# First attention in rounds of neighbouring queries, with its projection inside, and a quantised FFN that keeps its gate

### Which function is being tuned?

```python
# L0_xattn: K = 64, DH = 16
dist = jnp.clip(idx[None, :] - idx[:, None], -kk, kk) + kk
k_bias, v_bias = pos_k[dist], pos_v[dist]
attn_1 = jnp.einsum('bnqd,bnkd->bnqk', q, k)
attn_2 = jnp.einsum('bnqd,qkd->bnqk', q, k_bias)
w = jax.nn.softmax((attn_1 + attn_2) / jnp.sqrt(jnp.float32(DH)), axis=-1)
heads = jnp.einsum('bnqk,bnkd->bnqd', w, v) + jnp.einsum('bnqk,qkd->bnqd', w, v_bias)
x = x + hidden_of(heads) @ W_fc + b_fc
# L0_ffn: act_qdq takes max(abs) of the whole tensor as its scale
x_ = act_qdq(x_)
up = act_qdq(x_ @ lpbq_dequant(w_up).T)
gate = act_qdq(x_ @ lpbq_dequant(w_gate).T)
gate = act_qdq(gate * fixed_qdq_u16(jax.nn.sigmoid(gate)))
x = x + act_qdq(gate * up) @ lpbq_dequant(w_down).T
```

### Which lines change?

In the first attention a group is now 16 heads by eight neighbouring queries. The relative tables have the embedding of one clipped end subtracted (its part goes into the biases of k and v), so that the relative products cover only the keys within the clipping distance. Content scores take both float16 parts and two heads as 96 rows of one product and write 32 rows each, four side by side; their query blocks come by DMA instead of from GpSimd. The relative values are made in halves of 64 rows, so VectorE masks and sums 256 instead of 512 columns. GpSimd does the scaling that ScalarE did, the heads are summed and projected within the rounds, and the merging stage is gone. The projections store the high and low parts of the queries apart, with the queries of the high and low parts reordered as they are evicted, and load the table ends in 16 small transfers. In the FFN the first pass makes only the gate products and ScalarE copies them to SBUF; the second pass reads them there, takes the maxima of the up products, and GpSimd multiplies gate and sigmoid.

```diff
+                    for half in range(2):
+                        for h in range(H // 2):
+                            sp.dma_start(t["pk_ends"][h * DH:(h + 1) * DH, half:half + 1],
+                                         pk_ap[2 * K * half, :].unsqueeze(1)).then_inc(w_loaded, 16)
...
-                        if biased:
-                            sp.dma_start(q0_t[:, hh, bass.ds(2 * s, 2), :],
-                                         t["q_both"][:, hh, :, :].rearrange("p (b s) e -> p b (s e)", b=2)
+                        for i in (HI, LO):
+                            sp.dma_start(q1_t[i][:, hh, bass.ds(2 * s, 2), :],
+                                         t["qs"][i][:, hh, :].rearrange("p (b s) -> p b s", b=2)
                                          ).then_inc(q_stored, 16)
-                        else:
-                            for i in (HI, LO):
-                                sp.dma_start(q1_t[i][:, hh, bass.ds(2 * s, 2), :],
-                                             t["qs"][i][:, hh, :].rearrange("p (b s) -> p b s", b=2)
-                                             ).then_inc(q_stored, 16)
                     sp.wait_ge(v_out, s + 2)
                     sp.dma_start(v_t[:, bass.ds(s * TS, TS), :], t["vo"][:, :, :]).then_inc(v_stored, 16)
...
+        def relative_attention(tables, tables_ready, w_fc_ap, b_fc_ap):
...
+            in_dmas = 1 + len(SPLIT) * 2 * 3 + 2 * IN
...
+            LAG = 7
...
+                    for k, (pq, pk) in enumerate(SPLIT):
+                        for e in range(2):
+                            rows = slice((2 * k + e) * DH, (2 * k + e + 1) * DH)
+                            for c in range(2):
+                                sp.dma_start(t["q"][bb][rows, :, 6 * c + e, :], q_t[pq][:, b, c, e]).then_inc(done, 16)
+                            sp.dma_start(t["k"][bb][rows, :, :], k_t[pk][:, b, e]).then_inc(done, 16)
+                    for part in (HI, LO):
+                        for i in range(IN):
+                            sp.dma_start(t["q2"][bb][i * DH:(i + 1) * DH, part, :, :], q2_t[part][:, b, :, i, :]
+                                         ).then_inc(done, 16)
                     sp.dma_start(t["v"][bb][:, :, :], v_t[:, b]).then_inc(done, 16)
...
+                        for r in range(IN):
+                            sp.dma_start(r_by_i[:, it * 2 + bb, :, IN - 1 - r, :], t["r"][bb][r * DH:(r + 1) * DH, :, :]
+                                         ).then_inc(r_stored[bb], 16)
+                        sp.wait_ge(r_stored[bb], it * 16 * IN + 16 * IN)
+                        sp.dma_start(t["rt"][bb][:, :, :, :].rearrange("p t i g -> p t (i g)"), r_t[:, it * 2 + bb]
+                                     ).then_inc(r_loaded[bb], 16)
...
-                        for hh in range(2):
-                            out_ = t["qd"][buf][i][:, hh * 256:(hh + 1) * 256].rearrange("p (g h i) -> p g h i", g=GC, h=8)
-                            src = t["q"][bb][:, hh, :, i].rearrange("p (i g) -> p g i", g=GN)[:, GC * c:GC * (c + 1), :]
-                            nc.gpsimd.tensor_tensor(
-                                out_, src.unsqueeze(2).broadcast_to((P, GC, 8, IN)),
-                                block[:, :].unsqueeze(1).unsqueeze(3).broadcast_to((P, GC, 8, IN)), ALU.mult)
                         out_ = t["qd2"][buf][i][:, :].rearrange("p (g h i) -> p g h i", g=GC, h=H)
-                        src = t["q2"][bb][:, :, GC * c:GC * (c + 1), i].rearrange("p h g -> p g h")
+                        src = t["q2"][bb][:, i, :, GC * c:GC * (c + 1)].rearrange("p h g -> p g h")
                         ins = nc.gpsimd.tensor_tensor(
...
+                def sum_heads(it, n):
+                    if n % NC != NC - 1:
+                        return
+                    bb = n // NC % 2
+                    pool.wait_ge(r_loaded[bb], 16 * (it + n // NB2) + 32)
+                    pool.wait_ge(h_lo, it * 2 + n // NC + 1)
+                    nc.gpsimd.tensor_tensor(
+                        t["hsum"][:, :, :].rearrange("p t (g i) -> p t g i", i=IN),
+                        t["h"][bb][:, :, :].rearrange("p t (g i) -> p t g i", i=IN),
+                        t["rt"][bb][:, :, :, :].rearrange("p t i g -> p t g i"), ALU.add).then_inc(h_sum, 1)
...
+                rounds(pool, [(0, q_blocks), (1, scale), (2, low_v), (5, sum_heads), (6, low_heads)])
...
+                    for pp in range(2):
+                        for g in range(GC):
+                            for j in range(4):
+                                by_row = t["q"][bb][:, j, 4 * pp:4 * pp + 4, :].rearrange("p h (i g) -> p (h i) g", g=GN)
+                                nc.tensor.matmul(
+                                    psum[32 * j:32 * j + 32, buf * 2 + g // 2, (g % 2) * S:(g % 2 + 1) * S],
+                                    by_row[:, :, GC * c + g],
+                                    t["k"][bb][:, 2 * j + pp, :], start=(g % 2 == 0 and pp == 0), stop=False,
+                                    tile_position=(0, 32 * j), skip_group_check=True)
+                    pe.wait_ge(qd_ready, it * NB2 + n + 1)
                     for g in range(GC):
-                        s_g = psum[:, buf * 2 + g // 2, (g % 2) * S:(g % 2 + 1) * S]
-                        if relative:
-                            off = GN - 1 - (GC * c + g)
-                            for k, (pq, pk) in enumerate(SPLIT):
-                                nc.tensor.matmul(s_g, t["qd2"][buf][pq][:, g * P:(g + 1) * P],
-                                                 tables["kw"][pk][:, off:off + S], start=(g % 2 == 0 and k == 0),
-                                                 stop=False, skip_group_check=True)
-                        else:
-                            ins = nc.tensor.matmul(s_g, t["q"][bb][:, c, g // 2, (g % 2) * P:(g % 2 + 1) * P],
-                                                   t["k"][bb][:, c, :], start=True, stop=True)
-                    if relative:
-                        for pq, pk in SPLIT:
-                            for g in range(GC):
-                                for hh in range(2):
-                                    ins = nc.tensor.matmul(
-                                        psum[hh * 64:(hh + 1) * 64, buf * 2 + g // 2, (g % 2) * S:(g % 2 + 1) * S],
-                                        t["qd"][buf][pq][:, hh * 256 + g * 64:hh * 256 + (g + 1) * 64],
-                                        t["k"][bb][pk][:, hh, :], start=False, stop=True, skip_group_check=True)
+                        q_0 = (GC * c + g) * IN
+                        first, last = max(q_0 - K, 0), min(q_0 + IN + K, S)
+                        for half, (k_0, k_1) in enumerate(((first if q_0 < S - K else P, P),
+                                                           (P, last if q_0 >= K else P))):
+                            if q_0 >= S - K and half == 1:
+                                k_1 = S
+                            if k_0 >= k_1:
+                                continue
+                            off = (GN - 1) * IN - q_0 + k_0
+                            for pq, pk in SPLIT:
+                                ins = nc.tensor.matmul(
+                                    psum[:, buf * 2 + g // 2, (g % 2) * S + k_0:(g % 2) * S + k_1],
+                                    t["qd2"][buf][pq][:, g * P:(g + 1) * P],
+                                    tables["kw"][half][pk][:, off:off + k_1 - k_0], start=False, stop=True,
+                                    skip_group_check=True)
                     ins.then_inc(s_ps, 1)
...
+                    for g in range(GC):
+                        q_0 = (GC * c + g) * IN
+                        halves = [kt for kt in range(2) if (kt == 0 and q_0 < S - K) or (kt == 1 and q_0 >= K)]
+                        for kt in halves:
+                            for k, (pv, pw) in enumerate(SPLIT):
+                                by_i = wt[pw][:, kt, g * P:(g + 1) * P].rearrange("p (h i) -> p h i", i=IN)
+                                for j in range(2):
+                                    col = (GN - 1 - (GC * c + g)) * P + 64 * j
+                                    ins = nc.tensor.matmul(
+                                        psum[64 * j:64 * j + 64, 6, P + g * 64:P + (g + 1) * 64],
+                                        tables["vw"][pv][:, kt, col:col + 64], by_i[:, :, IN - 4 - 4 * j:IN - 4 * j],
+                                        start=(kt == halves[0] and k == 0), stop=(kt == halves[-1] and k == 2),
+                                        skip_group_check=True)
+                    ins.then_inc(v_done, 1)
+                def output(it, n):
+                    if n % NC != NC - 1:
+                        return
+                    pe.wait_ge(h_lo, it * 2 + n // NC + 2)
+                    pe.wait_ge(fc_added, it * 2 + n // NC + 1)
+                    for m in range(2):
+                        o = psum[:, 7, m * D:(m + 1) * D]
```

(123 more changed lines are left out.)

875 lines of the change are left out of this document (464 added, 411 removed).

### What did one profiled run look like?

How to read it: one execution, slowest core, us unless ns; L and a number is a source line. 1 busy time by engine, 2 the same in 40 slices (tenths; PEclk the granted TensorE clock), 3 DMA queues, 4 the chain that set the end, 5 groups by cost and what they waited for, 6 DMA issues and landing times.

```text
span 2859.0 us, 71762 instructions
## 1 busy us (share of the span) xinstructions
PE 2217.9 (78%) x26079; PEld 1707.8 (60%) x26079; DVE 1791.5 (63%) x4077; ACT 1481.8 (52%) x3860; POOL 1421.2 (50%) x1373
## 2 busy tenths in 40 slices
PE   0759999999999662697668685776777559799996
PEld 0438888888888532343227443554555458799995
DVE  5537777776777527647777656887888453333355
ACT  1437778777777511006664246888888222223321
POOL 2319889888989444000160004565556217522257
PEclk9889999999999965898898787999999759999998
DMA  5441121112111244000000243122222312222223
GB/s 148 125 132 25 25 47 25 44 28 45 27 31 40 50 151 143 0 0 0 0 0 0 91 155 60 31 42 33 30 37 37 106 61 75 67 86 86 82 76 117
DMA packets 266136, 168.74 MB, mean 59 GB/s; under 512 B 100988, under 2 KB 261270, under 8 KB 265622
## 3 DMA queue, kind: packets, MB, share of 16 engines
q1 hardware_dynamic: 259734, 148.31, 20.3%
q0 software_dynamic: 6144, 16.79, 1.9%
HBM read 98.29 MB, written 66.62 MB: 58 GB/s over the span
## 4 chain that ended last, share of the span: by engine, by line
POOL 34%; PE 33%; issue 19%; DVE 7%; ACT 3%; SPq 2%; DMA 1%; DVEq 1%; POOLq 1%; ACTq 0%
POOL q_blocks L643 10%; POOL q_blocks_rel L648 8%; POOL weights L655 7%; PE psum L1752 6%; PE psum L1160 4%; PE psum L249 3%; PE psum L1764 3%; PE psum L1216 2%; POOL job_yg L1639 2%; POOL xs_dr L1630 2%; POOL xh L1647 2%; POOL ff_a L1134 2%; PE psum L761 2%; PE psum L731 2%; PE psum L720 1%
## 5 line engine op out<-in xcount | busy, mean ns | idle before, releaser
L643 POOL TENSOR_TENSOR q_blocks<-q_b,block 128x256 f16<-128x256 f16 x512 | 384.0, 772 | 181.9 <-DMA q_by_i<-q_dr 103.9
L839 ACT ACTIVATE weights_t<-psum 128x512 f16<-128x512 f32 x512 | 278.9, 594 | 236.8 <-PE psum L731 236.2
L731 PE MATMUL psum<-ident,weights 128*128 128x128 f32 x2048 | 292.7, 288 | 137.8 <-POOL weights L655 131.0
L904 DVE SCALAR_TENSOR_TENSOR weights_t<-psum,weights_t 128x512 f16<-128x512 f32 x512 | 327.9, 680 | 43.0 <-ACT weights_t L839 42.7
L731 PEld LDWEIGHTS psum<-ident,weights 128*128 128x128 f32 x2048 | 232.5, 146 | 197.4 <-DVE weights_t L904 142.4
L655 POOL TENSOR_TENSOR weights<-weights,recip 128x1024 f32<-128x1024 f32 x128 | 242.2, 1892 | 199.3 <-DVE recip L899 199.3
L648 POOL TENSOR_TENSOR q_blocks_rel<-q_by_i,block 128x512 f16<-128x512 f16 x256 | 298.9, 1168 | 0.0
L823 ACT ACTIVATE weights<-masked_scores,negmax 128x256 f32<-128x256 f32 x512 | 253.1, 502 | 21.1 <-DVE negmax L894 21.1
L881 DVE TENSOR_REDUCE negmax<-psum 128x4 f32<-128x1024 f32 x128 | 156.8, 1225 | 161.4 <-PE psum L720 161.4
L823 ACT ACTIVATE weights<-psum,negmax 128x256 f32<-128x256 f32 x512 | 235.9, 488 | 10.8 <-DVE negmax L881 10.8
L1647 POOL TENSOR_TENSOR xh<-xh,xh 128x512 f16<-128x512 f32 (+1 forms) x142 | 128.4, 914 | 206.6 <-ACT xh L1814 205.3
(11 more groups left out here) (282 smaller groups left out, 4451.8 us busy)
## 6 DMA issues: line engine op xcount, KB each, us to landing
xs_dr<-zeros SPq DMA_DIRECT2D x6, 1664.0 KB, 14.9
job_x<-xs_dr SPq DMA_DIRECT2D x39, 256.0 KB, 2.9
y_dr<-job_y SPq DMA_DIRECT2D x39, 256.0 KB, 2.1
cin<-in_ctx SPq DMA_DIRECT2D x18, 512.0 KB, 3.8
v_b<-v_dr SPq DMA_DIRECT2D x36, 256.0 KB, 3.2
v_dr<-vo SPq DMA_DIRECT2D x16, 512.0 KB, 2.9
k_dr<-k_part SPq DMA_DIRECT2D x64, 128.0 KB, 1.9
q_b<-q_dr SPq DMA_DIRECT2D x108, 64.0 KB, 3.5
```

Source lines behind the costliest of these rows:

```text
L643: nc.gpsimd.tensor_tensor(out_, src.unsqueeze(2).broadcast_to((P, GC, 8, IN)), block[:, :].unsqueeze(1).unsqueeze(3).broadcast_to((P, GC, ...
L731: ins = nc.tensor.transpose(psum[:, 4 + kt, g * P:(g + 1) * P], t["w"][n % NW][:, g, kt * P:(kt + 1) * P], ident[:, :])
L839: nc.scalar.mul(t["wt"][n % 2][HI][:, kt, :], psum[:, 4 + kt, :], A_UP).then_inc(wt_hi, 1)
L904: nc.vector.scalar_tensor_tensor(t["wt"][n % 2][LO][:, kt, :], psum[:, 4 + kt, :], A_UP, t["wt"][n % 2][HI][:, kt, :], ALU.mult, ALU.subtr ...
```

### How long did it take before?

| | us |
|---|---|
| median of three runs | 2858.44 (2857.95 to 2861.86) |
| the profiled execution | 2861.01 |
| span of its trace | 2859.0 |
| TensorE busy | 2217.9 |
| VectorE busy | 1791.5 |
| ScalarE busy | 1481.8 |
| GpSimd busy | 1421.2 |

### What was predicted before the run?

TensorE and GpSimd, in one chain, were taken to bound the first attention at 4.9 us a round; 2858 - 120 - 75 - 60 + 10 gave about 2613 us, predicted as 2610, range 2510 to 2715.

### Did it help?

Run time went up by 4.0%.

The changed kernel takes 2974.5 us (median of four runs, 2970.2 to 2979.6), the one before 2860.2 us in the same session: a ratio of 1.0395, with a 95% interval of 1.038 to 1.0411. It is slower by 114 us where 250 us less were forecast.

What follows compares the result with a forecast made beforehand.

Steps and rivals of the forecast that it cites:

- both are in one chain, so I take 4.9 us a round: First attention: TensorE near 4.5 and GpSimd near 4.6 us a round, taken as 4.9 us, 140 us saved.
- GpSimd's budget: First attention: without four block products, with scaling and sums for the projection, GpSimd stands near 4.6 us a round.
- TensorE's: First attention: relative products 145 us, content 128, relative-value 115; TensorE loses about 164 us, near 4.5 us a round.
- The loads: First attention: a batch needs 35 loads instead of 12, many of 64-byte runs; 20 us given back.
- the net 120: First attention: 140 us saved by shorter rounds, less 20 us given back for the loads.
- The strongest way to slower: First attention: stores and reloads of 50 us make a batch 65 us instead of 48, kernel about 3000; slower 0.04.
- The projections: Projections ahead of the attention: more transfers and more, shorter evictions, 10 us more.
- The merging stage: Merging stage after the first attention: nearly all of a 72 us window and its barriers vanishes, 75 us less.
- The FFN: Quantised FFN: 24 gate products fall away, 68 us, of which 8 go to copies and longer hand-overs; 60 less.

### Why was the prediction wrong?

The direction failed: 2610 us were forecast, with a range to 2715, and the kernel takes 2974.5.

**The main cause** is a ring of dependences through the engines' instruction order in the first attention. GpSimd's block products (2.25 us), the relative products (0.84), VectorE's maxima (1.22) and reciprocal (0.17) and GpSimd's scaling (1.90) follow one another once a round, 6.43 us with the hand-overs, where the round before was 5.97 us and nearly all TensorE's (busy for 724 of 758 us). With the sums and the projection at a batch's end, stretches of a lower granted clock, and six rounds of 9.6 to 11.5 us, one in sixteen, where the programmed loop turns, the mean round became 7.47 us (948.9 us over 127 rounds): the rounds last 949 us instead of 758, which is 191 us more, and this outweighs all that was saved. It is shown, not argued: with the scaling one slot later on GpSimd, all work kept, the kernel took 2787.5 us and the rounds 756; with VectorE's reciprocal put ahead of its maxima, all work kept, 2797.0 us and 767.

**The step that failed** is "both are in one chain, so I take 4.9 us a round", which made a round out of the work of two engines, 4.5 us on TensorE and 4.6 on GpSimd. It measured 7.47. GpSimd's budget held: 4.6 us a round is about 593 us in all, which is what its rows add up to (289.7, 242.5 and 61.2). TensorE's held only for what was rewritten: the relative products were put at 145 us and took 144, the content products 128 and took 155, the relative-value products 115 and took 109; but the engine was busy for 5.1 us a round (646 of 949 us), in part since its unchanged transposes took 0.175 us each instead of 0.138, at a granted clock of 0.85 instead of 0.98. No budget comes near 7.47, though. Busy times added by engine bound a round from below; they say how long it is only if each engine can run ahead of the others. Moving the scaling from ScalarE to GpSimd joined two steps of the round on one engine, with a step of VectorE between them that stood in the wrong place of its list. With the scaling back on ScalarE the kernel took 2825.5 us. The two lists were in the diff, and following one scaling back through them would have given an estimate of about 6.8 us a round from what was known before: 2.34 for two block products, 1.13 for the relative products as they were forecast, 1.23 and 0.17 for VectorE's two steps, 1.89 for the scaling. VectorE's two, in the first attention of the kernel before:

```profile
L881 DVE TENSOR_REDUCE negmax<-psum 128x4 f32<-128x1024 f32 x127 | 155.5, 1225 | 160.6 <-PE psum L720 160.6
...
L899 DVE RECIPROCAL recip<-sums 128x4 f32<-128x4 f32 x126 | 21.2, 168 | 0.0
```

**The loads** were put at 20 us given back. In the changed kernel the ring hides them: there GpSimd waits for loads only ahead of the first round. With the ring open it waits 58 us for loads and 74 us for the heads read back, in all, between the first round and the last, and the rounds come out at 756 us, no better than before, though an undisturbed one takes 4.08. So the ring is not all of the miss: without it the kernel, at 2787.5 us, is still 73 us above the forecast's upper bound, and its rounds are some 118 us longer than the 638 that the forecast implies (758 less the net 120). Of this, 26 us went when sixteen of a batch's 35 loads were left out (2768.0 us for the kernel). With the heads summed two rounds later the kernel took 2817.6 us: the wait for the heads went, and the one for the loads grew from 58 to 170 us. What paces these rounds stays open in part. The strongest way to slower was told as stores and reloads of 50 us a batch, with about 3000 us for the kernel. In the changed kernel the queue took 26.5 us in one batch (693.9 to 720.4), and this was not how the time got lost; that 2974.5 lies near 3000 is chance.

**The projections** were put at 10 us more, with more and shorter evictions, and cost 56. The evictions got longer: ScalarE's eviction of 512 columns took 2.63 us with the queries written 64 bytes apart and 0.69 us in plain order (0.84 in the kernel before), and with plain order the kernel gained 17.5 us. The Trainium skill, page "SBUF — State Buffer", section "Door 1: The DMA port swizzle", says that SBUF works in 16-byte lines and that each access which crosses into a new line pays; by that rule the reordered writes pay once per element; the trace agrees, with a factor of 3.8 on ScalarE. By the timeline alone, about 10 us more lie ahead of the first step, 10 in longer steps, and 18 between the last eviction and the first block product, where the first load waits 9.3 us for VectorE to zero the new tiles of query blocks and 35 loads are issued instead of 12.

**What was right.** The merging stage gave back 50 us (75 forecast): 67 of 117 us remain between the last block product and the FFN's first step. The FFN gained 60 us as forecast: its gate products fell from 136 to 65 us, and the pass behind them, by its window, grew from 105 to 121 us. Another 26 us, not forecast, came from the second attention, whose code is the same; its granted clock was 0.97 instead of 0.93, and why was not tried.

The Trainium skill, page "Perfetto Trace Analysis", section "Identifying the Most-Contended Engine", tells to optimize the engine with the highest occupancy first, and to judge TensorE by its weight loads. Here that would be GpSimd, with 580 of 952 us ahead of 553 us of weight loads, or TensorE by its matmuls with 647. The runs do not bear it out: two of them took 178 and 187 us off with all work of both engines kept. The idle times and what ended them, 374, 376 and 250 us in a circle, named the limit.

### What carries over to other kernels?

Before a step is moved to another engine, write down what each engine does, in order, for one round of the pipeline, and follow the new step back: if the path returns to the same engine within one round, a round cannot be shorter than its sum, whatever the busy times say. Doing the step one round later, or swapping two entries of an engine's list, can open such a ring without taking away any work; here both did. When a round gets shorter, the queue that stores and loads a batch has less time as well; count its issues against the new round.

### What had not been expected of the hardware

A write every 64 bytes cost ScalarE 2.63 us instead of 0.69 for 512 columns of float16. VectorE, which then also reads one of its inputs 64 bytes apart, took 2.60 us for 512 columns, and in plain order 1.22 us for 1024.

The granted clock was lower behind longer idle gaps of TensorE: in the changed kernel a round's 24 relative products (of the same 1632 columns in all) took 0.94 us at 703.18 us, after a gap of 1.30, at a granted clock of 1.00, and 1.57 us at 711.18, after a gap of 4.15, at 0.58, with the lower of the two levels, 0.50, right behind them. The mean of the rounds was 0.85 of the upper of 1.2 and 2.4 GHz, where it was 0.98 with TensorE busy for 727 of 761 us.

Small transfers cost time on the queue that issues them: sixteen of 256 runs of 64 bytes held it for 7.8 us ahead of the changed kernel's rounds, and for 8.5 to 12.6 us within the rounds of the kernel that scales one slot later. It is not the number of runs alone: the one transfer of a batch's values, 256 runs of 1 KB, held it for 0.39 us in the same rounds.
